# Two-layer graph network with experts: the second layer's experts and the first graph sum by high and low parts

## What was changed

- First graph sum: ScalarE rounds each row of the adjacency to float32r (`adj_hi`), VectorE makes the rest (`adj_lo`) and splits the features in the same way; TensorE does 363 products of 256 columns in float32r in place of 121 in float32.
- Experts of the second layer: rows and hidden values are split on the way. A tile has 12 products of 512 columns for the first matrix (before: 4 in float32), and 8 of 512 and 8 of 256 columns for the second (before: 8 of 256 in float32). TensorE's order is one tile deeper, the rows have three buffers, the results two.
- The weights are split during the attention by GpSimd: 32 parts of 1024 columns are loaded, split and stored in DRAM (`w_split_d`). Both parts of four experts fill SBUF (`w_ring`); experts 4 to 7 replace experts 0 to 3 when these are done, each in three transfers that wait for one another. The choice of experts in the first layer waits until the last part is stored.
- Attention: `AHEAD` goes from 8 to 14, `TURN` from 2 to 4 for heads after the first, and a head's maxima are loaded before a third of the context is stored.
- GpSimd issues the loads of the experts' rows, which SyncE did before.

```diff
+RING = 4
+SPLIT = 1024
+PIECES = 3
+SLOTCOLS = 2 * B1AT
+LO1 = DT * F
+AT2 = 2 * DT * F
 ...
-        w_l1 = place("w_l1", [E, W1COLS])
-        half_l1 = arena + 4 * W1COLS * 4
+        assert arena + RING * SLOTCOLS * 4 <= top, (arena, top)
+
+
+        w_ring = place("w_ring", [RING, SLOTCOLS], F32R)
+        half_l1 = arena + RING // 2 * SLOTCOLS * 4
 ...
+        adj_hi = [place(f"adj_hi{i}", [NP], F32R) for i in range(2)]
+        adj_lo = [place(f"adj_lo{i}", [NP], F32R) for i in range(2)]
 ...
-        TURN = [(h + 1) * CHUNKS + h + min(2, (H - 1 - h) * CHUNKS) for h in range(H)]
+        TURN = [(h + 1) * CHUNKS + h + min(4 if h else 2, (H - 1 - h) * CHUNKS) for h in range(H)]
 ...
-        AHEAD = 8
+        AHEAD = 14
 ...
-                store_third(h, 1)
                 if h + 1 < H:
                     load_max(h + 1)
+                store_third(h, 1)
 ...
-            sp.dma_start(w_l1[:, 0:E // 2, :], a["w_l1"][:, 0:E // 2, :]).then_inc(s_w1, 16)
-
-
-            sp.wait_ge(s_scat1, 2 * 16 * T)
-            sp.dma_start(x1t[:, :], xs1_d[0:P, :]).then_inc(s_x1l, 16)
+            sp.dma_start(w_ring.bitcast(F32)[:, 0:RING // 2, :], w_split_d[:, 0:RING // 2, :]).then_inc(s_w1, 16)
 ...
+            sp.wait_ge(s_te, 1)
+            sp.wait_ge(s_w1, 32)
+            for e in range(RING, E):
+                due = sp.value_load(ends_due[0:1, e - RING:e - RING + 1], min_val=PRIMED + 1, max_val=PRIMED + TILES1)
+                sp.wait_ge(s_y1_ps, due)
+                for c in range(PIECES):
+                    cols = slice(c * SLOTCOLS // PIECES, (c + 1) * SLOTCOLS // PIECES)
+                    sp.dma_start(w_ring.bitcast(F32)[:, e - RING, cols], w_split_d[:, e, cols]).then_inc(s_ring, 16)
+                    sp.wait_ge(s_ring, PRIMED + 16 * ((e - RING) * PIECES + c + 1))
 ...
+            def load_part(n):
+                e, c = divmod(n, B1AT // SPLIT)
+                if n >= 2:
+                    pool.wait_ge(s_lo_out[n % 2], 16 * (n // 2))
+                pool.dma_start(part[n % 2][:, :], a["w_l1"][:, e, c * SPLIT:(c + 1) * SPLIT]).then_inc(s_part[n % 2], 16)
+
+            def split_rows(n, low):
+
+                e, c = divmod(n, B1AT // SPLIT)
+                if c < DT * F // SPLIT:
+                    return w_split_d[:, e, LO1 * low + c * SPLIT:LO1 * low + (c + 1) * SPLIT]
+                at = AT2 + 2 * (c * SPLIT - DT * F)
+                return w_split_d[:, e, at:at + 2 * SPLIT].rearrange("p (f b n) -> p f b n", b=2, n=D)[:, :, low, :]
+
+            def shaped(n, tile):
+                c = n % (B1AT // SPLIT)
+                return tile[:, :] if c < DT * F // SPLIT else tile[:, :].rearrange("p (f n) -> p f n", n=D)
+
+            load_part(0)
+            for n in range(PARTS1):
+                k = n % 2
+                pool.wait_ge(s_part[k], 16 * (n // 2 + 1))
+                if n:
+                    pool.wait_ge(s_hi_out, 16 * n)
+                pool.tensor_copy(part_hi[:, :], part[k][:, :]).then_inc(s_part_split, 1)
+                pool.wait_ge(s_part_split, 2 * n + 1)
+                pool.dma_start(split_rows(n, 0), shaped(n, part_hi.bitcast(F32))).then_inc(s_hi_out, 16)
+                if n + 1 < PARTS1:
+                    load_part(n + 1)
+                for half in (slice(0, SPLIT // 2), slice(SPLIT // 2, SPLIT)):
+                    last = pool.tensor_tensor(part_lo[k][:, half], part[k][:, half], part_hi.bitcast(F32)[:, half],
+                                              ALU.subtract)
+                last.then_inc(s_part_split, 1)
+                pool.wait_ge(s_part_split, 2 * n + 2)
+                pool.dma_start(split_rows(n, 1), shaped(n, part_lo[k].bitcast(F32))).then_inc(s_lo_out[k], 16)
+            pool.wait_ge(s_hi_out, 16 * PARTS1)
 ...
+            def load_rows1(t):
+                if t >= 3:
+                    pool.wait_ge(s_x1_ps, t - 2)
+                    pool.wait_ge(s_goal, t - 2)
+                pool.dma_start(x1t[t % 3][:, :], xs1_d[t * P:(t + 1) * P, :]).then_inc(s_x1l[t % 3], 16)
+
+            pool.wait_ge(s_scat1, 2 * 16 * T)
+            for t in range(5):
+                load_rows1(t)
             pool.wait_ge(s_sum0, 16)
             for t in range(TILES1):
+                if t + 5 < TILES1:
+                    load_rows1(t + 5)
                 pool.wait_ge(s_y1, PRIMED + t + 1)
                 if t:
                     pool.wait_ge(s_sum, t * 16)
                 pool.indirect_dma_start(
                     out=sum_d[:, :], out_offset=bass.IndirectOffsetOnAxis(ap=goal[:, t:t + 1], axis=0),
-                    in_=y1t[:, :], in_offset=None, bounds_check=NP + P - 1, oob_is_err=True,
+                    in_=y1t[t % 2][:, :], in_offset=None, bounds_check=NP + P - 1, oob_is_err=True,
                     compute_op=ALU.add).then_inc(s_sum, 16)
 ...
+            for j in range(T):
+                act.wait_ge(s_adj0[j % 3], 16 * (j // 3 + 1))
+                if j >= 2:
+                    act.wait_ge(s_g0_row, j - 1)
+                act.activation(adj_hi[j % 2][:, :], adj0[j % 3][:, :], ACT.Identity).then_inc(s_ahi, 1)
 ...
-            def gelu1(t):
+
+            def gelu1(t, k, first=False):
                 e = act.value_load(tile_expert[0:1, bass.ds(t, 1)], min_val=0, max_val=E - 1)
                 act.wait_ge(s_h1t_ps, t + 1)
-                act.wait_ge(s_y1_ps, PRIMED + t)
+                if not first:
+                    act.wait_ge(s_h1lo, t)
                 for f in range(FT):
                     last = act.activation(h1[:, f, :], ps[:, 4 + f // 4, (f % 4) * P:(f % 4 + 1) * P],
-                                          ACT.Gelu_apprx_tanh, bias=w_l1[:, bass.ds(e, 1), B1AT + f])
-                last.then_inc(s_h1, 1)
-
-            with act.Fori(0, TILES1) as t:
-                gelu1(t)
+                                          ACT.Gelu_apprx_tanh, bias=b1_l1[:, bass.ds(e, 1), f])
+                last.then_inc(s_h1f, 1)
+                act.wait_ge(s_h1f, t + 1)
+                if not first:
+                    act.wait_ge(s_y1_ps, PRIMED + t - 1)
+                act.activation(h1_hi[k][:, :, :], h1[:, :, :], ACT.Identity).then_inc(s_h1, 1)
+
+            gelu1(0, 0, first=True)
+            gelu1(1, 1)
+            with act.Fori(1, TILES1 // 2) as i:
+                for k in range(2):
+                    gelu1(i * 2 + k, k)
+            gelu1(TILES1 - 1, 0)
 ...
-            def graph0(j, k, first, last):
+            def sums0(t):
+                return ps[:, t // 2, (t % 2) * D:(t % 2 + 1) * D]
+
+            for j in range(T):
                 pe.wait_ge(s_hid, j + 1)
+                pe.wait_ge(s_ahi, j + 1)
                 for t in range(T):
-                    mm = pe.matmul(ps[:, t // 2, (t % 2) * D:(t % 2 + 1) * D], adj0[k][:, t * P:(t + 1) * P],
-                                   nat[:, j, :] if first else nat[:, bass.ds(j, 1), :].rearrange("p a d -> p (a d)"),
-                                   start=first and t % 2 == 0, stop=last, skip_group_check=True)
+                    rows_at = adj_hi[j % 2][:, t * P:(t + 1) * P]
+                    pe.matmul(sums0(t), rows_at, hid_hi[:, j, :], start=j == 0 and t % 2 == 0, stop=False,
+                              skip_group_check=True)
+                    pe.matmul(sums0(t), rows_at, hid_lo[:, j, :], start=False, stop=False, skip_group_check=True)
+                pe.wait_ge(s_alo, j + 1)
+                for t in range(T):
+                    mm = pe.matmul(sums0(t), adj_lo[j % 2][:, t * P:(t + 1) * P], hid_hi[:, j, :], start=False,
+                                   stop=j == T - 1, skip_group_check=True)
                 mm.then_inc(s_g0_row, 1)
-
-            for j in range(2):
-                pe.wait_ge(s_adj0[j], 16)
-                graph0(j, j, j == 0, False)
-            with pe.Fori(0, 3) as i:
-                for k in range(3):
-                    pe.wait_ge(s_adj0[(2 + k) % 3], i * 16 + (16 if k == 0 else 32))
-                    graph0(i * 3 + (2 + k), (2 + k) % 3, False, False)
 ...
             def up1(t):
-                e = pe.value_load(tile_expert[0:1, bass.ds(t, 1)], min_val=0, max_val=E - 1)
+                slot_of = pe.value_load(tile_slot[0:1, bass.ds(t, 1)], min_val=0, max_val=RING - 1)
+                need = pe.value_load(tile_need[0:1, bass.ds(t, 1)], min_val=PRIMED, max_val=PRIMED + 16 * PIECES * (E - RING))
+                pe.wait_ge(s_ring, need)
                 pe.wait_ge(s_x1t, t + 1)
                 pe.wait_ge(s_h1pre, t)
+
+                def part_of(at):
+                    return w_ring[:, bass.ds(slot_of, 1), at:at + 512].rearrange("p a n -> p (a n)")
+
                 for b in range(2):
                     for kt in range(DT):
                         at = kt * F + b * 512
-                        mm = pe.matmul(ps[:, 2 + b, :], x1t_t[:, kt, :],
-                                       w_l1[:, bass.ds(e, 1), at:at + 512].rearrange("p a n -> p (a n)"),
```

(198 more changed lines are left out.)

82 lines of the change are left out of this document (36 added, 46 removed).

## The program it belongs to

```python
x = x + adj @ (layernorm(x) * W)                       # first graph layer
x = x + block0(layernorm(x))      # 8-head attention, then 8 experts, top 2, with a capacity
x = x + graph_attention(layernorm(x), adj, W, attn_l, attn_r)   # second graph layer
# second layer's experts, on xf = layernorm(x):
probs = softmax(xf @ Wg + bg); comb = probs * top2_mask
for e in range(8):
    h = gelu(xf @ W1[e] + b1[e])                       # 256 -> 1024
    out = out + comb[:, e:e+1] * (h @ W2[e] + b2[e])   # 1024 -> 256
x = x + out
```

## Where the time went without the edit

| what | value |
| --- | --- |
| time of the profiled execution | 995.35 us |
| its span | 993.6 us |
| TensorE busy | 813.3 us (82%) |
| VectorE, ScalarE, GpSimd busy | 509.9, 389.2, 112.0 us |
| granted TensorE clock, mean | 0.914 of full speed |
| share of the chain that ended last: TensorE, issue, VectorE, DMA | 74%, 10%, 7%, 3% |
| chain by line: L1209, L1191 (second layer's experts), L895 (first graph sum) | 11%, 10%, 5% |
| attention, 200 to 300 us: TensorE busy of each 50 us | 50.00 us |
| one gelu of ScalarE L866 (8 for a tile), its table load (once for a tile) | 383 ns, 1283 ns |
| VectorE L1656, copy of 1024 columns; L1663, 256 columns times a factor | 1225 ns, 484 ns |
| GpSimd L659, sum of 2816 columns; L645, difference of 352 columns | 6140 ns, 929 ns |
| GpSimd L687, adding a tile to the sums: busy; from issue to landing | 1544 ns; 3.8 us |
| transfer of the weights of four experts, 8208 KB | 23.7 us |

### Its profile

How to read it: one execution, slowest core, us unless ns; L and a number is a source line. 1 busy time by engine, 2 the same in 40 slices (tenths; PEclk the granted TensorE clock), 3 DMA queues, 4 the chain that set the end, 5 groups by cost and what they waited for, 6 DMA issues and landing times.

```text
span 993.6 us, 12839 instructions
## 1 busy us (share of the span) xinstructions
PE 813.3 (82%) x3873; PEld 568.9 (57%) x3874; DVE 509.9 (51%) x1052; ACT 389.2 (39%) x798; POOL 112.0 (11%) x100
## 2 busy tenths in 40 slices
PE   4977899999999896149999276964459999999993
PEld 4866555555555444039999265852326666666663
DVE  4025676666666837538888238776312222222220
ACT  1005435555555654026665144212014444444441
POOL 2000200000000000350000400000711111111111
PEclk9998979999999998669999687987579999999997
DMA  7499722223331010033551483325232222222212
GB/s 264 149 275 318 190 74 72 65 42 71 80 71 37 22 32 4 32 132 109 215 196 41 143 339 117 116 84 255 91 100 32 32 32 32 32 33 32 32 27 66
DMA packets 53654, 101.57 MB, mean 102 GB/s; under 512 B 17614, under 2 KB 46054, under 8 KB 51920
## 3 DMA queue, kind: packets, MB, share of 16 engines
q1 hardware_dynamic: 47328, 92.20, 29.0%
q0 software_dynamic: 6288, 8.89, 5.0%
HBM read 70.80 MB, written 25.35 MB: 97 GB/s over the span
## 4 chain that ended last, share of the span: by engine, by line
PE 74%; issue 10%; DVE 7%; DMA 3%; ACT 2%; POOL 2%; SPq 1%; POOLq 0%; ACTq 0%; DVEq 0%
PE ps L1209 11%; PE ps L966 10%; PE ps L1191 10%; PE ps L946 7%; PE ps L895 5%; PE ps L958 5%; PE ps L1140 4%; PE ps L1056 4%; PE ps L1058 3%; PE ps L1057 3%; PE ps L1200 3%; PE ps L1155 1%; PE ps L883 1%; PE ps L919 1%; PE ps L1117 1%
## 5 line engine op out<-in xcount | busy, mean ns | idle before, releaser
L1350 DVE TENSOR_REDUCE mx<-ps 128x1 f32<-128x452 f32 x264 | 148.8, 622 | 70.2 <-PE ps L946 68.9
L743 ACT ACTIVATE expo<-ps 128x452 f32<-128x452 f32 x264 | 124.3, 551 | 89.9 <-PE ps L958 88.9
L966 PE MATMUL ps<-expo,v_st 128*64 128x452 f32 (+1 forms) x576 | 116.8, 527 | 0.0
L1209 PE MATMUL ps<-w_l,h 128*128 x464 | 109.1, 389 | 6.7 <-ACT h L866 4.1
L866 ACT ACT_TABLE_LOAD x29 | 37.2, 1283 | 189.4 <-PE ps L1200 189.4
L946 PE MATMUL ps<-k_st,q_st 96*128 96x452 f32 x264 | 105.8, 413 | 4.6 <-DVE mx L1350 2.7
L1191 PE MATMUL ps<-w_l,x1t_t 128*128 x232 | 106.0, 600 | 1.6 <-DVE x1t_t L1644 1.6
L1209 PEld LDWEIGHTS ps<-w_l,h 128*128 128x128 f32 x464 | 86.9, 192 | 24.7 <-issue 13.8
L958 PE MATMUL ps<-q_st,k_st 98*128 98x452 f32 x264 | 96.8, 387 | 2.3 <-ACT expo L743 2.0
L1656 DVE COPY h1pre<-ps 128x1024 f32<-128x1024 f32 x29 | 35.5, 1225 | 107.4 <-PE ps L1191 107.4
L946 PEld LDWEIGHTS ps<-k_st,q_st 96*128 96x128 f32 x264 | 50.8, 193 | 49.1 <-DVE mx L1350 34.9
(11 more groups left out here) (231 smaller groups left out, 1255.2 us busy)
## 6 DMA issues: line engine op xcount, KB each, us to landing
w_l<-w_l SPq DMA_DIRECT2D x8, 2053.0 KB, 8.2
w_l<-w_l SPq DMA_DIRECT2D x2, 8208.0 KB, 23.7
adj<-adj_t SPq DMA_DIRECT2D x22, 704.0 KB, 4.1
xs_d<-zeros SPq DMA_DIRECT2D x1, 3842.5 KB, 26.2
x1t<-xs_d SPq DMA_DIRECT2D x29, 132.5 KB, 2.1
q_st<-q_hi_d SPq DMA_DIRECT2D x16, 176.0 KB, 3.1
k_st<-k_hi_d SPq DMA_DIRECT2D x16, 176.0 KB, 4.1
xs_d<-zeros SPq DMA_DIRECT2D x1, 2176.0 KB, 10.4
```

What stands on the lines that cost most here:

```text
L743: act.activation(expo[g % 8][:, :], ps[:, 3 + g % 3, 0:QC], ACT.Exp, scale=SCALE).then_inc(s_exp, 1)
L966: return pe.matmul(ps[at:at + 2 * DK, 6 + g // T % 2, lo:hi], v_st[h % 2][:, kt, :], expo[g % 8][:, lo:hi], start=kt < 2, stop=kt == T - 1 ...
L1209: mm = pe.matmul(ps[:, 6, 0:D], h1[:, f, :], w_l1[:, bass.ds(e, 1), at:at + D].rearrange("p a n -> p (a n)"), start=f == 0, stop=f == FT - 1)
L1350: dve.tensor_reduce(mx4[:, n // KB, n % KB:n % KB + 1], ps[:, i % 3, 0:KC], AX_X, ALU.max).then_inc(s_mx, 1)
```

## Forecast, written ahead of the run

TensorE was taken to set the time where the change acts. From 997.5 us, 45 for the second layer's experts and 8 for the graph sum came off, 6 for tile tails and transfers were added: 950 us, between 930 and 978.

## Timing with the edit

New time over old: 0.9672, so faster.

The changed kernel takes 964.76 us (median of 4 runs, 961.25 to 969.49) against 997.38 us before (median of 4). The ratio is 0.9672, with a 95% interval of 0.9632 to 0.9711, so it is 33 us faster. The profiled execution took 961.25 us.

The account below looks back on a forecast made before the run.

Parts of the forecast that it names:

- The main cause: Second layer's experts: TensorE's unbroken chain sets the time; a tile falls from 8.34 to 6.8 us, saving 45 us over 29.
- The price of one product: Float32r products cost 0.47 ns a column, read from the first layer's experts: 0.241 us for 512 columns, 0.120 for 256.
- The first graph sum: First layer's graph sum: 54.61 us of float32 products become 44 us, 10 less, about 2 taken back; 8 us saved.
- the allowance: First graph sum: the first splits, ahead of the first product, take back about 2 us of the gain.
- The term that failed: Attention: transfers of the split weights beside it cost perhaps 3 us more.
- The rival that did not come: GpSimd's splitting at 10 us a part or more delays the choice of experts some 60 us: about 1010 us; slower, chance 0.05.
- ScalarE and VectorE stayed below: Second layer's experts: other engines come close but stay below TensorE; VectorE needs about 5.5 us a tile.
- The attention's order: Attention: it keeps its TensorE work, so its reordering gives little; no separate size was given.

## Looking back

### Why the prediction was right in its direction and 15 us short

**The main cause: the second layer's experts.** The forecast was 950 us; 964.76 us were measured, within its range of 930 to 978. The forecast rested on TensorE being the only limit of the second layer's experts, where one tile took 8.34 us and 29 tiles follow one another. That held. After the change a tile takes 6.9 us, and the stage, from its first product to the start of its last, 209.0 us against 250.6. These 41.6 us are the gain, and I had forecast 45. With float32 products put back and all else kept, the kernel took 996.88 us (ratio 0.9972 to the kernel before, against 0.9672): the price of the products makes about 30 us of the time, 32.6 us of the stage. Of the missing 15 us about 3 lie here, about 4 in the first graph sum, and about 8 in the splitting beside the attention.

**The price of one product.** I took 0.47 ns a column from the first layer's experts, which gave 0.241 us for 512 columns and 0.120 us for 256. Measured were 0.23 and 0.12 us. The 20 + 8 products of a tile take 5.74 us, forecast 5.8. In float32 they took 3.44 + 3.45 = 6.89 us. The Trainium skill, "FP8 and Floating Point Precision", section "TensorE Precision Notes", states that a true FP32 product makes 4 passes through the array; if each of the three products is one pass, they would by that cost three quarters, an estimate of 5.2 us. The trace shows 5.74, or 0.83 of 6.89.

**What I had put down to the products and was not theirs.** Before the change the two product groups of a tile took 7.15 us, and 0.10 us passed in issue. With the new order and float32 products they took 6.89 us and no issue was left: a tile of 7.98 us instead of 8.34. So 9.0 us of the stage's 41.6 come from the rest of its rewriting. Whether it is the deeper order or the further row buffers was not separated. I had put the whole gain down to the products: that 45 came so near to 41.6 is in part luck.

**The first graph sum: forecast 8 us, measured about 4.** The products are as cheap as forecast (0.12 us each, 363 of them 44 us). But the start moved from 12.7 to 15.9 us, since ScalarE first norms all of its tiles and then rounds the first row of the adjacency; I had allowed 2 us. In four other runs with the same code of this stage it moved to 14.2 to 14.5 us only, so the allowance was about right, and what I had left out is a wait: the fourth row's load took 12.53 us, which stopped TensorE for 1.3 us, and 13.4 to 14.2 us in those four, which stopped it for 2.0 to 3.7. Faster products use up the three rows loaded in front sooner. The new load of the small biases, 32 bytes a piece, stands in front of that row. That it delays the row is likely: with the sum back in float32 and this load kept, the row was issued at 20.5 us and landed 7.8 us later; before the change it was issued at 20.0 and landed 4.0 us later. Taking out the load alone was not tried. With this sum alone back in float32 the kernel took 970.20 us, 4.7 us more by the ratios, with intervals that overlap.

**The term that failed: the splitting beside the attention.** I allowed perhaps 3 us for its transfers and nothing for GpSimd's arithmetic. With the splitting left out, the kernel took 954.94 us (ratio 0.9565, interval 0.9543 to 0.9586): the splitting costs 11 us. With the arithmetic alone it took 958.38 us (0.9589 to 0.9623), so that about 4 us go to the arithmetic as it ran there. About 7 are left for the transfers and for what the arithmetic does behind 273 us, where alone it had already ended; these two were not separated. I had compared the busy shares of the engines, and TensorE's 50 of 50 us. What ends last at a change of heads is a short chain: VectorE's maximum, its negation, a turn by TensorE, a load. The transfers lengthen the loads and stores (the last one of the context took 5.83 us, against 3.62 without the splitting and 3.54 with the arithmetic alone), and the arithmetic holds up VectorE's steps. The Trainium skill, "SBUF — State Buffer", section "Who interferes with whom", says that VectorE and GpSimd share a pair of ports as an exclusive lock, and that a `tensor_scalar` can need it. The traces agree: the negation of 11 columns took 173 ns without GpSimd's arithmetic beside it, and up to 1571 ns with it; one of GpSimd's differences takes 1341 ns on average. How much of that reaches TensorE is less clear: its waits for the maxima and the negated maxima, between 130 and 382 us, sum to 2.4 us without the splitting, 3.4 with the arithmetic alone and 3.8 with the whole. So about 1 us of the arithmetic's 4 is found there. About 1 more, an estimate, is the clock, which stood at its lower level for the first 3.6 us of the products with the values in that trace and for 1.2 us in the one without the splitting. The rest stays open.

In three traces such a stall was followed by a fall of TensorE's clock, which makes it dearer. With float32 products put back in the second layer's experts, and the changed kernel's attention, TensorE waited 2.8 us for the negated maxima, and the products with the values took 245.5 us from first to last. The timeline of this trace within 328 to 334 us (start, length, engine, what) shows the negation end as GpSimd's two differences end:

```profile
329.35 2.49 POOL L725 TENSOR_TENSOR part_lo<-part,part_hi 128x512 fp32r<-128x512 f32 x2
330.37 1.51 DVE L1488 TENSOR_SCALAR m_hl<-negm 128x11 fp32r<-128x11 f32 x1
```

Windows of this trace (busy us, instructions of each engine, granted clock, DMA share, GB/s):

```profile
320.00:330.00 10.00, 9.39 (x45) 4.96 (x41) 6.33 (x12) 5.87 (x13) 7.26 (x9) 1.00 0.77 236
330.00:340.00 10.00, 7.77 (x22) 2.98 (x22) 9.28 (x8) 3.06 (x7) 8.63 (x8) 0.58 0.54 183
340.00:350.00 10.00, 9.50 (x38) 3.93 (x37) 10.00 (x2) 5.59 (x12) 6.88 (x8) 0.91 0.60 206
```

The granted clock falls to a mean of 0.58 of full speed after the wait, so most of that window stands at the lower level of 1.2 GHz, and TensorE does 22 products where it did 45. With the attention's order set back the same happened: the negation took 1.54 us, TensorE waited 2.6, the clock of 330 to 350 us was 0.74 and the stretch 241.3 us. With the first graph sum back in float32 the step behind the negation, also on 11 columns, took 3.08 us and ended with GpSimd's differences; TensorE waited 3.6 us for the next maximum, the clock was 0.50 from 162 to 164 us and the stretch 240.4 us. The profiled execution of the changed kernel kept full clock from 150 to 350 us, and its stretch took 235.4 us.

This may be why the splitting costs 11 us by the medians, and only 7.0 us between the two profiled executions (961.25 us with it, 954.21 without). The changed kernel's four times are 961.25, 961.66, 967.86 and 969.49 us, with its median in the gap between them; without the splitting all five times lie within 954.21 to 958.11 us. The three executions whose clock fell took 1001.78, 971.42 and 969.11 us, where the shortest of the same kernels took 992.81, 964.34 and 964.46. No execution of the changed kernel above the gap was profiled, so this is not shown.

**The rival that did not come.** GpSimd, at 10 us a part or more, would have held up the choice of the first layer's experts. I had named this as the way to about 1010 us. The 32 parts began 8.3 us apart (126.0 to 383.3 us), near the 7 to 8 us forecast, and GpSimd then waited 27.3 us for the row numbers. ScalarE and VectorE stayed below TensorE's 6.9 us a tile, as forecast: between 800 and 900 us they were busy for 48 and 62 us, and TensorE for 99.9.

**The attention's order.** Set back to what it was, it left the kernel at a ratio of 0.9678 against 0.9672. I had given it little, and no gain could be measured.

The account by these runs: about 30 us from the products of the second layer's experts, 9 from the rest of that stage, 4 from the first graph sum, and 11 us given back to the splitting: 32 us, against 33 measured. The parts come from times and from single traces, so that they add up so closely is no proof of each.

### What to carry to other kernels

Where one engine's products fill a stage without a gap, the price of a product read from another stage of the same kernel forecasts the gain well; compare the whole group with its neighbours' gaps, since a new order can remove these too. Work moved to an idle engine beside a full one is not free: look for the short chain that ends last at each turn of the loop, and for what the new work's transfers and ports do to it, not at busy shares. The same applies to faster products: they need their first operands, and the loads behind those, sooner.

### What was not expected of the hardware

A VectorE operation on 11 columns that takes 172 ns took up to 1571 ns beside GpSimd's arithmetic in the changed kernel, and up to 2489 with only the attention's order set back, while the reductions from PSUM beside it kept their 621 ns (622 before). And a wait of 2.8 us in the attention was followed by a window with a mean granted clock of 0.58, and in another run a wait of 2.6 us by one of 0.74 over 20 us.
